# Second expert layer by thirds: up products of N=456, and a slot's up products in one run

### What is the reference?

```python
def _L1_ffn_ref(x, Wg, W1, W2, W3):
    HIDDEN, NUM_EXPERTS, TOP_K = 682, 8, 2
    gate_logits = jnp.einsum('bsd,ed->bse', x, Wg)
    top_v, top_i = jax.lax.top_k(gate_logits, TOP_K)
    ...
    gating = jax.nn.softmax(sparse_logits, axis=-1)
    h1 = jnp.einsum('bsd,ehd->bseh', x, W1)
    h2 = jnp.einsum('bsd,ehd->bseh', x, W2)
    hidden = jax.nn.silu(h1) * h2
    expert_out = jnp.einsum('bseh,edh->bsed', hidden, W3)
    return jnp.einsum('bsed,bse->bsd', expert_out, gating)
...
x = x + jnp.tanh(g_ffn[1]) * _L1_ffn_ref(_layernorm(x, axis=-1), ...)
```

### Which lines change?

The hidden width is done in thirds instead of halves: one matmul computes both sides of a third (2 x 228 = 456 columns) into one PSUM bank, so that a slot has 18 up matmuls of N=456 where it had 24 of N=342. TensorE's order in slot s becomes: the six turns of s, all up products of s+1, the turn of slot s+2's rows, the six down products of s. ScalarE and VectorE split a third's weights as one piece, right behind that third's SiLU and gate. GpSimd's slot is gather of s+2, then scatter of s. The weights are laid out to match, with the same number of bytes. The old function keeps only the first expert layer.

```diff
-        resident = layer == 1
...
+    def experts_by_thirds(self, slots):
+        nc, ins, ps = self.nc, self.ins, self.ps
+        U = 3
+        HW = F1_PAD // U
+        CW = HW // 2
+        UP, units = KC * 2 * HW, U * slots
+        W, W_dram, w_in = self.W_all, ins["We1"], [self.w1_in]
+        with ExitStack() as ctx:
+            sb = lambda name, shape, dt=F32: ctx.enter_context(nc.sbuf_tensor("f_" + name, shape, dt))
+            Ws = [sb(f"Ws{i}", [P, 2, KC, 2 * HW], F32R) for i in range(U)]
+            xT = [sb(f"xT{i}", [P, 2, KC, P], F32R) for i in range(2)]
+            aT = [sb(f"aT{i}", [P, 2, P]) for i in range(U)]
+            xin = [sb(f"xin{i}", [P, D]) for i in range(2)]
+            act_ = [sb(f"act{i}", [P, HW]) for i in range(U)]
+            y = sb("y", [P, D])
+            from_tok = [sb(f"from{i}", [P, 1], I32) for i in range(2)]
+            to_row = sb("to", [P, 1], I32)
+            x_in = [self.sem(f"f_x_in{i}") for i in range(2)]
+            (y_out, from_ready, to_ready, x_turned, x_high, x_low, w_high, w_low, up_done, D_done, sil_ready,
+             act_ready, a_turned, a_ready, y_read) = (self.sem("f_" + n) for n in (
+                 "y_out", "from_ready", "to_ready", "x_turned", "x_high", "x_low", "w_high", "w_low", "up_done", "D_done",
+                 "sil_ready", "act_ready", "a_turned", "a_ready", "y_read"))
+            BT, BY, BX = (3, 4, 3), 5, 7
+            def every(eng, slot):
+                for s in range(2):
+                    slot(s, s)
+                with eng.Fori(1, (slots - 1) // 2) as i:
+                    for par in range(2):
+                        slot(i * 2 + par, par)
+                slot(slots - 1, (slots - 1) % 2)
+            first = lambda s, count: isinstance(s, int) and s < count
+            last = lambda s: isinstance(s, int) and s == slots - 1
+            raw = lambda ex, u: W[:, bass.ds(ex * U + u, 1), 0:UP].rearrange("p a (k c) -> p (a k) c", k=KC)
+            down = lambda ex, u, c: W[0:CW, bass.ds(ex * U + u, 1), UP + c * D:UP + (c + 1) * D].rearrange("p a d -> p (a d)")
+            def expert_of(eng, s):
+                return eng.value_load(self.slot_expert[0:1, bass.ds(s, 1)], min_val=0, max_val=E - 1)
+            with nc.Block() as block:
+                @block.sync
+                def _(sp):
+                    for ex in range(E):
+                        if ex == EARLY:
+                            sp.wait_ge(x_turned, 2)
+                            for late in range(EARLY, E):
+                                sp.dma_start(W[:, U * late:U * late + U, :], W_dram[U * late:U * late + U].rearrange(
+                                    "a p c -> p a c")).then_inc(self.w1_of[late], 16)
+                        sp.wait_ge(self.w1_of[ex], 16)
+                        sp.sem_inc(w_in[0], 16)
+                @block.tensor
+                def _(pe):
+                    def up(s, par):
+                        pe.wait_ge(x_low, s + 1)
+                        for u in range(U):
+                            pe.wait_ge(w_low, s * U + u + 1)
+                            if not first(s, 1):
+                                pe.wait_ge(act_ready, s * U + u - U + 1)
+                            parts = [(i, j, k) for i, j in ((0, 0), (0, 1), (1, 0)) for k in range(KC)]
+                            for m, (i, j, k) in enumerate(parts):
+                                mm = pe.matmul(ps[:, u, 0:2 * HW], xT[par][:, i, k, :], Ws[u][:, j, k, :],
+                                               start=m == 0, stop=m == len(parts) - 1)
+                            mm.then_inc(up_done, 1)
+                    def product_D(s, par):
+                        ex = expert_of(pe, s)
+                        if not first(s, 2):
+                            pe.wait_ge(y_read, s - 1)
+                        for n, u in enumerate((0, 2, 1)):
+                            pe.wait_ge(a_ready, s * U + n + 1)
+                            for c in range(2):
+                                mm = pe.matmul(ps[:, BY + par, 0:D], aT[u][0:CW, c, :], down(ex, u, c),
+                                               start=n == 0 and c == 0, stop=n == U - 1 and c == 1)
+                        mm.then_inc(D_done, 1)
+                    def turn_a(s):
+                        for u in (0, 2, 1):
+                            pe.wait_ge(act_ready, s * U + u + 1)
+                            at = 2 * P * (u == 2)
+                            for c in range(2):
+                                mm = pe.transpose(ps[0:CW, BT[u], at + c * P:at + (c + 1) * P],
+                                                  act_[u][:, c * CW:(c + 1) * CW], self.ident)
+                            if u:
+                                mm.then_inc(a_turned, 1)
+                    def turn_x(s, par):
+                        pe.wait_ge(x_in[par], (s - par) * 8 + 16)
+                        for k in range(KC):
+                            mm = pe.transpose(ps[:, BX, k * P:(k + 1) * P], xin[par][:, k * P:(k + 1) * P], self.ident)
+                        mm.then_inc(x_turned, 1)
+                    def slot(s, par):
+                        turn_a(s)
+                        if not last(s):
+                            up(s + 1, 1 - par)
+                            turn_x(s + 2, par)
+                        product_D(s, par)
+                    turn_x(0, 0)
+                    pe.wait_ge(x_low, 1)
+                    turn_x(1, 1)
+                    up(0, 0)
+                    every(pe, slot)
+                @block.scalar
+                def _(act):
+                    def high(u, ex):
+                        act.sem_inc(self.carried, 1)
+                        act.copy(Ws[u][:, 0], raw(ex, u)).then_inc(w_high, 1)
+                    def silu(s, u):
+                        act.wait_ge(up_done, s * U + u + 1)
+                        act.activation(act_[u][:], ps[:, u, 0:HW], ACT.Silu).then_inc(sil_ready, 1)
+                    def copy_a(s):
+                        if not first(s, 1):
+                            act.wait_ge(D_done, s)
+                        for n, us in enumerate(((0, 2), (1,))):
+                            act.wait_ge(a_turned, s * 2 + n + 1)
+                            for u in us:
+                                at = 2 * P * (u == 2)
+                                act.copy(aT[u][0:CW, :, :], ps[0:CW, BT[u], at:at + 2 * P].rearrange("p (c t) -> p c t", t=P)
+                                         ).then_inc(a_ready, 1)
+                    def high_x(s, par):
+                        act.wait_ge(x_turned, s + 1)
+                        act.copy(xT[par][:, 0], ps[:, BX, 0:D].rearrange("p (k t) -> p k t", k=KC)).then_inc(x_high, 1)
+                    def slot(s, par):
+                        copy_a(s)
+                        if last(s):
+                            return
+                        ex = expert_of(act, s + 2)
+                        act.wait_ge(w_in[0], ex * 16 + 16)
+                        for u in range(U):
+                            silu(s + 1, u)
+                            high(u, ex)
+                        high_x(s + 2, par)
+                    ex = expert_of(act, 0)
+                    act.wait_ge(w_in[0], ex * 16 + 16)
+                    high(0, ex)
+                    high_x(0, 0)
+                    high(1, ex)
+                    high(2, ex)
+                    high_x(1, 1)
+                    ex = expert_of(act, 1)
+                    act.wait_ge(w_in[0], ex * 16 + 16)
+                    for u in range(U):
+                        silu(0, u)
+                        high(u, ex)
+                    every(act, slot)
+                @block.vector
+                def _(e):
+                    def low(s, u, ex):
+                        e.wait_ge(w_high, s * U + u + 1)
+                        e.tensor_tensor(Ws[u][:, 1], raw(ex, u), Ws[u][:, 0].bitcast(F32), ALU.subtract).then_inc(w_low, 1)
+                    def low_x(s, par):
+                        e.wait_ge(x_high, s + 1)
+                        e.tensor_tensor(xT[par][:, 1], ps[:, BX, 0:D].rearrange("p (k t) -> p k t", k=KC),
+                                        xT[par][:, 0].bitcast(F32), ALU.subtract).then_inc(x_low, 1)
+                    def gate(s, u):
+                        e.wait_ge(sil_ready, s * U + u + 1)
+                        e.tensor_tensor(act_[u][:], act_[u][:], ps[:, u, HW:2 * HW], ALU.mult).then_inc(act_ready, 1)
+                    def weighted_y(s, par):
+                        e.wait_ge(D_done, s + 1)
+                        if not first(s, 1):
+                            e.wait_ge(y_out, s * 16)
+                        e.tensor_scalar(y[:], ps[:, BY + par, 0:D], self.slot_gate[:, bass.ds(s, 1)], None,
+                                        ALU.mult).then_inc(y_read, 1)
+                    def slot(s, par):
+                        if not last(s):
+                            ex = expert_of(e, s + 2)
```

(118 more changed lines are left out.)

### Where does the old version spend its time?

One profiled execution on the slowest core, in us unless ns is written; L12 is line 12 of the kernel. 1 busy time (PEld: TensorE's weight loads), 2 busy tenths in 40 slices (PEclk: granted clock), 3 DMA queues, 4 the chain that ended last, 5 costly groups with the idle time before them and its releaser, 6 DMA issues. The chain is left out here.

```text
span 1329.6 us, 22155 instructions
## 1 busy us (share of the span) xinstructions
PE 1186.8 (89%) x6698; PEld 1026.4 (77%) x6699; DVE 907.8 (68%) x1564; ACT 756.8 (57%) x1429; POOL 505.4 (38%) x450
## 2 busy tenths in 40 slices
PE   6986699999975699999999999999964899999996
PEld 4565588888854588878887888788854899999995
DVE  5775466666636588758885888588746576766773
ACT  2112366666633488738873887477711566666663
POOL 0000122222233367526752675196501344444442
PEclk9995599999997799999999999999976999999998
DMA  8501576666714234314421442044137622222221
GB/s 281 231 0 64 211 250 235 227 239 243 239 58 140 51 81 111 72 23 96 113 67 25 96 114 50 18 95 105 40 134 290 222 36 36 35 39 32 39 36 24
DMA packets 50685, 149.48 MB, mean 112 GB/s; under 512 B 6624, under 2 KB 26848, under 8 KB 42432
## 3 DMA queue, kind: packets, MB, share of 16 engines
q1 hardware_dynamic: 39872, 131.64, 32.1%
q0 software_dynamic: 9792, 16.52, 6.4%
q10 hardware_dynamic: 960, 0.53, 0.1%
HBM read 97.42 MB, written 14.55 MB: 84 GB/s over the span
## 5 line engine op out<-in xcount | busy, mean ns | idle before, releaser
L1543 POOL TENSOR_TENSOR p_Pr<-p_Pr,p_den 128x1024 f32<-128x1024 f32 x128 | 242.3, 1895 | 247.7 <-DVE p_den L1428 247.6
L780 PE MATMUL ps<-e_Ws,e_xT 128*128 128x342 f32 (+1 forms) x1488 | 310.1, 358 | 2.7 <-DVE e_xT L919 2.7
L780 PEld LDWEIGHTS ps<-e_Ws,e_xT 128*128 128x128 f32 x1488 | 250.9, 192 | 23.9 <-issue 3.4
L1346 ACT CAST p_Ph<-ps 128x512 fp32r<-128x512 f32 x256 | 138.2, 591 | 79.5 <-PE ps L1224 78.8
L1436 DVE TENSOR_TENSOR p_Pl<-ps,p_Ph 128x512 fp32r<-128x512 f32 x256 | 164.3, 683 | 24.1 <-ACT p_Ph L1346 23.8
L1423 DVE TENSOR_REDUCE p_nmax<-ps 128x1 f32<-128x1024 f32 x128 | 154.7, 1208 | 21.5 <-PE ps L1215 21.5
L1215 PE MATMUL ps<-p_K,p_Q 128*128 128x512 f32 x512 | 146.2, 407 | 10.4 <-DMA p_Q<-p_qHL 10.4
L925 DVE TENSOR_TENSOR e_act<-e_act,ps 128x342 f32<-128x342 f32 (+1 forms) x124 | 71.6, 577 | 118.6 <-PE ps L780 113.4
L1336 ACT ACTIVATE p_Pr<-ps,p_nmax 128x1024 f32<-128x1024 f32 x128 | 144.3, 1127 | 14.1 <-DVE p_nmax L1423 13.4
L1224 PE MATMUL ps<-const,p_Pr 128*128 128x128 f32 x1024 | 136.9, 277 | 8.1 <-DVE p_Pl L1436 4.2
L914 DVE TENSOR_TENSOR e_Ws<-W_all,e_Ws 128x684 fp32r<-128x684 f32 x156 | 132.2, 869 | 16.1 <-ACT e_Ws L848 16.1
(11 more groups left out here) (208 smaller groups left out, 1889.9 us busy)
## 6 DMA issues: line engine op xcount, KB each, us to landing
e_W<-in_We SPq DMA_DIRECT2D x46, 1024.0 KB, 5.3
W_all<-in_We SPq DMA_DIRECT2D x8, 2136.0 KB, 15.0
p_K<-p_kHL SPq DMA_DIRECT2D x64, 256.0 KB, 4.5
p_Q<-p_qHL SPq DMA_DIRECT2D x64, 256.0 KB, 4.3
W_down<-in_We SPq DMA_DIRECT2D x1, 8192.0 KB, 24.3
p_kv<-p_hold SPq DMA_DIRECT2D x6, 512.0 KB, 5.9
X<-in_x SPq DMA_DIRECT2D x1, 2048.0 KB, 12.2
C<-in_ctx SPq DMA_DIRECT2D x1, 2048.0 KB, 17.2
```

The lines of the kernel that those rows point to most:

```text
L780: mm = pe.matmul(out, lhs(i, k), rhs(j, k), start=start and m == 0, stop=stop and m == len(parts) - 1)
L1346: act.copy(Ph[(t // 2) % 2][:, 4 * g:4 * g + 4, (t % 2) * P:(t % 2 + 1) * P], ps[:, BTA + g, :].rearrange("p (c q) -> p c q", q=P)).then_i ...
L1543: pool.tensor_tensor(Pr[t % 3][:], Pr[t % 3][:], den[:, t:t + 1].broadcast_to([P, KEYS]), ALU.mult).then_inc(s_norm, 1)
```

### What were the times without the change?

| what | value |
|---|---|
| time, median of 3 (lowest to highest) | 1334.83 us (1332.54 to 1335.14) |
| profiled execution: its time, its span | 1331.43 us, 1329.6 us |
| mean granted TensorE clock | 0.944 |
| busy over the span: PE, DVE, ACT, POOL | 89%, 68%, 57%, 38% |
| up products of the second expert layer (L780 in the last 330 us), busy | 169.0 us, x936 |
| its down products (L810), busy | 115.6 us, x468 |
| its weights' low parts (L914), mean of one | 869 ns, x156 |
| scatter with add (L983), mean of one on POOL | 1753 ns, x39 |
| gather (L968), mean of one on POOL | 1000 ns, x40 |
| twelve up products in the chain that ended last | 1.89 us |

### Did it help?

Change in run time: +20.2%.

| | before | changed |
|---|---|---|
| time, median | 1334.3 us (1332.54 to 1335.14, 4 runs) | 1603.87 us (1598.89 to 1607.36, 4 runs) |
| ratio to before, 95% interval | | 1.2025 [1.1997, 1.2053] |
| span of the profiled execution | 1329.6 us | 1605.5 us |
| mean granted clock | 0.944 | 0.874 |

The changed kernel is slower by 270 us, more than twice the forecast +107 us. Only 37 slots hold the stall that was forecast, so it is 7.3 us for each of them: 14.5 us a slot instead of 7.25, and 14.51 us is also the mean distance of the weighted outputs in the trace. VectorE and ScalarE are busy for as long as before (908.0 and 758.8 us against 907.8 and 756.8), so the work did not grow there.

What follows compares the result with a forecast made beforehand. The prediction took a one-slot ring through scatter, gather, turn and down products as the bound: 10.2 us a slot instead of 7.25, over 37 slots +109 us. It predicted 1442 us, between 1418 and 1468.

Steps and rivals of the forecast that it cites:

- the forecast +107 us: Whole kernel: predicted 1442 us, slower; 37 slots were to add 109 us; chance of slower 0.96.
- the stall that was forecast: Second expert layer, 37 slots: TensorE has some 4.3 us of work against 6.8 us of fetching, and stands still otherwise.
- a ring that closes within one slot: Second expert layer: weighted output of s-1, scatter, gather, rows landed, turn, down products of s, weighted output of s.
- the length of the ring: Second expert layer, each of 37 slots: 10.2 us from one weighted output to the next, instead of 7.25 us.
- weighted output starts, to gather issued: GpSimd: 3.98 us from weighted output's end to gather's issue, scatter's issue included, plus the output's own 0.48 us.
- to the turn of the rows: Fetch of slot s+2's rows: they land 2.8 us after the gather's issue.
- to the first down product: TensorE: the turn of slot s+2's rows holds the sequence for 0.27 us.
- down products: TensorE, slot s: six records take 1.20 us, so the slot's twelve take 2.40 us.
- to the next weighted output: After the down products: draining the last, signals and the output's own 0.48 us add about 0.8 us.
- the turns and up products that it put against the fetching: TensorE, one slot: some 4.3 us of turns and up products to put against 6.8 us of fetching.
- Gain of N=456: TensorE: 18 up products of N=456 instead of 24 of N=342, worth about 0.1 us a slot.
- The other side, 1330 us if the gather did not wait behind the scatter: GpSimd's order: without that wait TensorE's or VectorE's sum, about 7.1 us, sets the slot; no separate chance given.

### Why the direction was right and the size wrong

**The main cause: a ring that closes within one slot.** In the changed kernel TensorE turns the rows of slot s+2 ahead of the down products of slot s, while GpSimd issues that gather behind the scatter of slot s-1, which needs the weighted output of s-1. So one slot's output waits for a fetch that waits for the output before. With nothing but GpSimd's order changed, each gather one slot earlier, the kernel takes 1331.9 us instead of 1603.9, 0.9983 of the time before [0.9968, 0.9998]: the ring holds all of the 270 us. It was forecast as such, by tracing which issue stands behind which in three engines' orders. So it is in the traces: in a slot of the changed kernel GpSimd stood idle for 8.4 us until the weighted output came, with the gather behind the scatter in its order, and with only TensorE's turn moved behind the down products a finished sum of them sat on VectorE from before 1210 until 1212.5 us behind the rows' low part, whose rows had not landed.

**The step that failed is the length of the ring**, put at 10.2 us a slot; it was 14.5. Two groups of its terms were too small: the down products, which were put in at full clock, and the links between the engines.

*The clock.* The forecast took the down products at 2.40 us, as read in the kernel before at a granted clock of 1.00 (1196 to 1203 us), and its sum has no term for a lower one. They took 4.0 to 4.8 us in all 37 slots, 4.59 in the mean: TensorE had stood still for 3.0 to 5.4 us ahead of the turn, and in the two slots read the granted clock over the down products was 0.60 and 0.50. With the wait filled by 36 unused turns they took 2.46 us in 36 of 37 slots, the granted clock over 100 us stretches was 1.00 from 1100 to 1400 us and 0.98 in the next, and the kernel 1532.6 us: 71 us less, 1.9 us for each of 37 slots. The price is paid inside the ring because the down products are the first long work after the wait: in the slot shown above the granted clock was 0.50 over them and 0.99 over the up products that follow.

*The links themselves.* At full clock the ring was 12.5 us, not 10.2. The means of 37 slots, with 36 unused turns in the wait (nearly all at full clock) and in the changed kernel itself, against what had been put in the sum:

| link | forecast | with 36 unused turns | changed kernel |
|---|---|---|---|
| weighted output starts, to gather issued | 4.46 (3.98 + 0.48) | 4.98 | 4.77 |
| to the turn of the rows | 2.8 | 3.38 | 3.30 |
| to the first down product | 0.27 | 0.98 | 1.03 |
| down products | 2.40 | 2.50 | 4.59 |
| to the next weighted output | 0.3 | 0.63 | 0.82 |
| ring | 10.2 | 12.5 | 14.5 |

The largest is the 0.7 us ahead of the first down product. TensorE's sequencer loads the expert's number there; as long as TensorE had work queued this cost nothing (0.27 us before), but behind the wait it lies bare. With that load alone moved ahead of the up products the gap fell to 0.3 us and the kernel to 1566.8 us. The first line is the copy of the gather's indices on GpSimd: it took 0.76 us before, and where it still did so in the changed kernel the line was 4.2 to 4.3 us, below the forecast; in most slots it took 1.5 to 1.7 us, and the line was 5.0 to 5.3. The rows landed 3.1 us behind the issue in the median instead of 2.8; why is open. The 0.3 us to the next weighted output had no row behind it in the forecast.

So of 1603.9 - 1442 = 162 us missing in the forecast, the clock is 71 us by the difference of the two runs. The slots' own sums give it some 84 (2.3 us a slot: 4.59 - 2.50 in the down products, 0.82 - 0.63 behind them), as the links ahead of the down products were 0.2 us longer in the run with unused turns. The other 78 to 91 us, 2.1 to 2.5 us a slot, are the links. Two smaller slips of the forecast do not bear on this: its sum gives 1444 us (1334.8 + 109) and not 1442, and the turns and up products that it put against the fetching are 4.5 us in the rows and not 4.3.

**Gain of N=456: next to nothing.** About 0.1 us a slot was forecast. With the gathers issued a slot earlier TensorE runs without a gap, as before, and its slot is 7.28 us in the mean against 7.26: 18 up products take 3.63 us against about 3.67 for 24 of N=342, while the twelve down records (2.48 against about 2.43) and the six turns of the activation (0.91 against about 0.87) give it back. The 0.17% that this kernel is ahead lies at the edge of its interval, and the slots do not show it.

**The other side, 1330 us if the gather did not wait behind the scatter,** was the right price of the ring: with the wait taken away by the order of issue, the kernel took 1331.9 us.

**A smaller error of the same kind came later.** Moving only the turn behind the down products was expected to open the ring, at 1340 to 1375 us; it took 1408.6, since the weighted output stood behind the low part of the rows of s+2 in VectorE's order. With the weighted output put ahead of that low part as well it took 1364.7.

### What carries over to other kernels?

When an order is turned round on one engine, write out the issue order of every engine and follow each result to the next use of it: a ring that used to span two slots may now close in one, and its length, not any engine's busy share, is the slot. Sum the ring with every link as it is behind a wait, not as it is when the engine has work queued: loads of registers come bare (here 0.7 us), and what follows a wait on TensorE may run at a lower clock (here the down products in all 37 slots, at a granted 0.50 to 0.60 behind waits of 3.0 to 5.4 us), which a wait inside a ring pays in each turn of it. The cheapest mend is the order of issue: here one gather more issued ahead on GpSimd took back 270 us.

### What did the runs show of the hardware that was not expected?

- In the slot read, the granted clock still was 1.00 over the stand-still and the turn behind it (1313.5 to 1318.5 us), 0.51 in the half microsecond after, in which TensorE is idle, and 0.50 over the down products (1319.0 to 1323.9 us). The row of this stand-still gives no warning of the low clock that follows.
- A stand-still of 1.5 to 2.1 us ahead of the turn, with 0.8 to 0.9 us more behind it, was followed by down products at full clock (2.46 us at a granted 1.00) in some slots and at a lower one (3.8 to 4.8 us at 0.50 to 0.63) in others of the same run. More TensorE work, 36 turns of no use in each slot, made the kernel 71 us faster.
- The register load on TensorE's sequencer cost about 0.7 us where it stood right behind the wait: 1.03 us from the turn to the first down product with it, 0.29 without, in the mean.
- The copy of the gather's 128 indices on GpSimd took 0.76 us or 1.5 to 1.75 us, and what VectorE does meanwhile tells which. The long ones hold a whole low part of weights on VectorE (1.1 us) and end 0.02 to 0.04 us behind it: so do all 175 long copies in the loops of the eight traces, while the 113 short ones meet at most the first 0.16 us of one. No run moved the copy or the low part alone, so that the one holds up the other is a reading of the traces. A long and a short one of the changed kernel:

```profile
1312.46 1.59 POOL L1183 COPY f_from<-gather_idx 128x1 int32 x1
1312.91 1.11 DVE L1135 TENSOR_TENSOR f_Ws<-W_all,f_Ws 128x912 fp32r<-128x912 f32 x1 [0.68 <-ACT f_Ws L1083]
...
1327.48 0.76 POOL L1183 COPY f_from<-gather_idx 128x1 int32 x1
...
1328.27 1.11 DVE L1135 TENSOR_TENSOR f_Ws<-W_all,f_Ws 128x912 fp32r<-128x912 f32 x1 [0.57 <-ACT f_Ws L1083]
```
